# Expert rows reached through a slot-to-token table instead of a row scatter

**Profile.** How to read it: one execution, slowest core, us unless ns; L and a number is a source line. 1 busy time by engine, 2 the same in 40 slices (tenths; PEclk the granted TensorE clock), 3 DMA queues, 4 the chain that set the end, 5 groups by cost and what they waited for, 6 DMA issues and landing times. The chain is left out here.

```text
span 2217.2 us, 37610 instructions
## 1 busy us (share of the span) xinstructions
PE 1738.1 (78%) x9298; PEld 1238.6 (56%) x9299; DVE 1146.7 (52%) x2918; ACT 1049.3 (47%) x3034; POOL 1106.3 (50%) x1614
## 2 busy tenths in 40 slices
PE   6599999899899899999989999863002877777893
PEld 4366666666566566656656666652002666665773
DVE  4456666565666566666656665548201333333446
ACT  2366566566656666665656566530000222222353
POOL 2656565565566565655655565513773000126426
PEclk7699999999999999999999999875556999999997
DMA  4111112121112112111211211101223555668734
GB/s 162 40 43 53 48 45 57 26 68 50 33 49 63 39 39 74 31 47 44 54 46 46 59 45 47 39 2 43 104 104 116 175 175 172 200 202 258 220 119 121
DMA packets 248181, 186.23 MB, mean 84 GB/s; under 512 B 120752, under 2 KB 221360, under 8 KB 247728
## 3 DMA queue, kind: packets, MB, share of 16 engines
q1 hardware_dynamic: 208048, 125.27, 20.0%
q0 software_dynamic: 12288, 33.57, 4.9%
q10 hardware_dynamic: 27648, 25.18, 3.3%
HBM read 95.34 MB, written 88.61 MB: 83 GB/s over the span
## 5 line engine op out<-in xcount | busy, mean ns | idle before, releaser
L1639 PE MATMUL ps<-cst,xr 128*128 128x128 f32 x384 | 80.2, 292 | 220.4 <-DMA xr<-pairs 219.9
L1672 PE MATMUL ps<-we,xeT 128*128 x768 | 215.2, 405 | 31.1 <-issue 20.6
L1575 POOL DMA_INDIRECT early<-pairs,idx x80 | 75.8, 948 | 325.5 <-DMA pairs<-yr 291.5
L1196 POOL TENSOR_TENSOR gm<-cst,sc 128x512 f32<-128x512 f32 x64 | 78.5, 1246 | 258.9 <-DVE sc L941 258.9
L1217 POOL TENSOR_TENSOR tmp<-Zb 64x14 f32<-64x14 f32 (+6 forms) x448 | 168.7, 377 | 64.0 <-DMA Zb<-blocks_in 30.9
L1220 POOL TENSOR_TENSOR Zb<-Zb,tmp 64x14 f32<-64x14 f32 (+6 forms) x448 | 173.2, 387 | 35.1
L1672 PEld LDWEIGHTS ps<-we,xeT 128*128 128x128 f32 x768 | 151.7, 203 | 65.7 <-issue 40.9
L1639 PEld LDWEIGHTS ps<-cst,xr 128*128 128x128 f32 x384 | 48.8, 149 | 248.7 <-DMA xr<-pairs 235.8
L925 DVE SCALAR_TENSOR_TENSOR yc<-raw,pkq,yc 128x512 f32<-128x512 f32 x192 | 170.1, 886 | 11.1 <-ACT yc L693 7.2
L1730 DVE COPY xeT<-ps 128x256 f32<-128x256 f32 x192 | 80.5, 419 | 183.6 <-PE ps L1639 183.3
L402 PE MATMUL proj<-xT,wv 128*128 128x512 f32 x256 | 169.0, 798 | 0.0
(11 more groups left out here) (218 smaller groups left out, 4297.8 us busy)
## 6 DMA issues: line engine op xcount, KB each, us to landing
pairs<-zeros SPq DMA_DIRECT2D x24, 1024.0 KB, 4.5
xr<-pairs SPq DMA_DIRECT2D x192, 128.0 KB, 2.7
we<-w_e SPq DMA_DIRECT2D x64, 384.0 KB, 3.3
pairs<-yr ACTq DMA_DIRECT2D x192, 128.0 KB, 2.6
blocks_in<-LT SPq DMA_DIRECT2D x64, 256.0 KB, 2.3
XT<-blocks_out SPq DMA_DIRECT2D x128, 64.0 KB, 2.4
XTp<-blocks_out SPq DMA_DIRECT2D x128, 32.0 KB, 2.0
wkq<-w_kq SPq DMA_DIRECT2D x8, 256.0 KB, 2.7
```

The lines of the kernel that those rows point to most:

```text
L1196: pt_(gm[:, g].rearrange("p (v c) t -> p v c t", v=2), uinc.unsqueeze(1).unsqueeze(1).to_broadcast([P, 2, 2, P]), src.unsqueeze(3).to_broa ...
L1639: m = nc.tensor.transpose(PS[u % 2][:, k * P:(k + 1) * P], xr[u % U][:, k * P:(k + 1) * P], ident)
L1672: m = nc.tensor.matmul(PS[2 + u % 2][:, 0:2 * INTER], xeT[u % 2][:, k * P:(k + 1) * P], we[:, bass.ds(at[k], 2 * INTER)], start=k == 0, st ...
```

**Starting point.**

- median of three runs: 2208.96 us
- profiled execution, its time / its span: 2219.14 us / 2217.2 us
- granted TensorE clock, mean of the span: 0.871
- routing up to the slot numbers `idx`: to about 1527 us
- scatter to `pairs`, up to the first tile's transposes: about 1527 to 1698 us
- expert loop, 192 tiles: about 1698 to 2150 us
- last gathers, sum, norm, store: about 2150 to 2217 us
- TensorE / VectorE / ScalarE / GpSimd busy: 78% / 52% / 47% / 50%

**Task.**

```python
x = layernorm(x + attention(x))                      # x: 2048 tokens x 256
probs = softmax(x @ gate_w.T)                        # 2048 x 64
topk_w, topk_idx = top_k(probs, 8)
combine = (one_hot(topk_idx, 64) * topk_w[..., None]).sum(1)
for e in range(64):
    h = silu(x @ w1[e].T) * (x @ w3[e].T)            # inner width 128
    out += combine[:, e, None] * (h @ w2[e].T)
x = layernorm(x + out)
```

**Change tried.** The scatter goes. From each slot number the kernel takes the high part (slot // 128, the tile) and the low part (slot % 128). For each of the 128 columns of `idx` it makes two one-hot matrices over 128 partitions, one 192 wide that holds the token's number, on VectorE, and one 128 wide, in turn on VectorE and on ScalarE; TensorE multiplies them and sums all 128 products in one PSUM bank, which then holds the token of each slot (0 in a padded slot). The normalised rows go once to DRAM (`tokens`). In the expert loop GpSimd gathers the rows of each tile through the table into a ring of 64 tiles, which lies in the memory of `early`; the early results are gathered behind them, as the ring comes free. The combine weights `wj`, before computed in the routing block, are computed in the loop in 96 steps, and TensorE's and VectorE's loops are unrolled.

```diff
+HOTS = 4
+XRING = 8 * U
 # routing block, sync engine
+                for t in range(NT):
+                    sp.wait_ge(x1d, t + 1)
+                    sp.dma_start(toks[t * P:(t + 1) * P, :], acc[:, t, :]).then_inc(x1_st, 16)
 # routing block, GpSimd
-                pool.wait_ge(idxd, 1)
-                for t in range(NT):
-                    for j in range(TOPK):
-                        nc.gpsimd.indirect_dma_start(out=xs, out_offset=bass.IndirectOffsetOnAxis(idx[:, t, j:j + 1].bitcast(U32), 0),
-                                                     in_=acc[:, t, :], in_offset=None).then_inc(scat, 16)
-                pool.wait_ge(scat, 16 * NT * TOPK)
 # routing block, ScalarE
+                for n in range(0, NT * TOPK, 2):
+                    if n >= HOTS:
+                        act.wait_ge(hot_p, n - HOTS + 1)
+                    nc.scalar.activation(apart[n // 2 % 2], cst[:, C_IOTA:C_IOTA + P], ACT.Square, bias=lo_n[:, n:n + 1]).then_inc(hot_a, 1)
+                    act.wait_ge(hot_a, n + 1)
+                    nc.scalar.activation(hot_lo[n % HOTS], apart[n // 2 % 2], ACT.Relu, scale=-1.0, bias=1.0).then_inc(hot_a, 1)
 # routing block, TensorE
+                for n in range(NT * TOPK):
+                    pe.wait_ge(slotd, HOT_AT + n + 1)
+                    if n % 2 == 0:
+                        pe.wait_ge(hot_a, n + 2)
+                    nc.tensor.matmul(LB[0][:, 0:XT_TILES], hot_lo[n % HOTS], hot_hi[n % HOTS], start=n == 0, stop=n == NT * TOPK - 1).then_inc(hot_p, 1)
 # routing block, VectorE
+                for n in range(NT * TOPK):
+                    if n >= HOTS:
+                        dve.wait_ge(hot_p, n - HOTS + 1)
+                    a = ts(hot_hi[n % HOTS], cst[:, C_IOTA:C_IOTA + XT_TILES], hi_f[:, n:n + 1], cst[:, C_TOK + n // TOPK:C_TOK + n // TOPK + 1], ALU.is_equal, ALU.mult)
+                    if n % 2:
+                        a = ts(hot_lo[n % HOTS], cst[:, C_IOTA:C_IOTA + P], lo_f[:, n:n + 1], None, ALU.is_equal)
+                    a.then_inc(slotd, 1)
+                dve.wait_ge(hot_p, NT * TOPK)
+                nc.vector.tensor_copy(tok_i, LB[0][:, 0:XT_TILES])
 # expert loop, sync engine
-                    wait(sp, trd, (turn, u - U), 1)
-                    sp.dma_start(xr[u], xs[bass.ds(tile * P, P), :]).then_inc(x_in[u], 16)
 # expert loop, GpSimd
+                for tile in range(XT_TILES):
+                    turn, u = tile // U, tile % U
+                    if tile >= XRING:
+                        wait(pool, trd, (turn - XRING // U, u), 1)
+                    if turn:
+                        pool.wait_ge(x_in[u], 16 * turn)
+                    nc.gpsimd.indirect_dma_start(out=early[:, tile % XRING, :], out_offset=None, in_=toks,
+                                                 in_offset=bass.IndirectOffsetOnAxis(tok_i[:, tile:tile + 1].bitcast(U32), 0)).then_inc(x_in[u], 16)
                 for n in range(NT * EARLY):
+                    if n >= NT * EARLY - XRING:
+                        last = XT_TILES - XRING + early_at(n)
+                        wait(pool, trd, (last // U, last % U), 1)
 # expert loop, TensorE and VectorE (one step of wj a tile, over a quarter of the tokens)
-                run_turns(pe, step)
+                for tile in range(XT_TILES):
+                    step((tile // U, tile % U), first=tile == 0, last=tile == XT_TILES - 1)
+                    # VectorE only:
+                    if 1 <= tile <= 3 * NG * TOPK:
+                        pick_weight(tile - 1)
```

More of the change, by code:

```diff
@@ L40 @@
 C_U = C_TAU + 2
-NCONST = C_U + 8
+C_IOTA = C_U + 8
+C_TOK = C_IOTA + 192
+NCONST = C_TOK + 16
 NE, TOPK, INTER = 64, 8, 128
@@ L57 @@
 LATE_TILES = 4
+HOT_AT = 4
+HOTS = 4
+XRING = 8 * U
+assert XRING <= NT * EARLY <= XT_TILES - XRING
 assert NT % LNG == 0
 UBITS = U.bit_length() - 1
-assert XT_TILES % U == 0 and XT_TILES <= 2 * P and U == 1 << UBITS and UBITS * U <= 24 and NCONST == C_U + U
+assert XT_TILES % U == 0 and XT_TILES <= 2 * P and U == 1 << UBITS and UBITS * U <= 24 and C_IOTA == C_U + U and C_TOK == C_IOTA + XT_TILES and NCONST == C_TOK + NT
 ZROWS = 4
@@ L1301, in _, with experts @@
                 t_scale(LAST, g)
-def experts(nc, cst, acc, gate_t, w_e, xs, out):
+def experts(nc, cst, acc, gate_t, w_e, toks, xs, out):
     with ExitStack() as ctx:
@@ L1345, in experts @@
         wj = sb("wj", TOPK, NT)
-        early = sb("early", NT, EARLY, HID)
+        early = sb("early", NT * EARLY, HID)
+        tok_i = sb("tok_i", XT_TILES, dt=I32)
+        hi_i, lo_i = sb("hi_i", NT * TOPK, dt=I32), sb("lo_i", NT * TOPK, dt=I32)
+        hi_f, lo_f, lo_n = sb("hi_f", NT * TOPK), sb("lo_f", NT * TOPK), sb("lo_n", NT * TOPK)
+        hot_hi = [sb(f"hot_hi{i}", XT_TILES) for i in range(HOTS)]
+        hot_lo = [sb(f"hot_lo{i}", P) for i in range(HOTS)]
+        apart = [sb(f"apart{i}", P) for i in range(2)]
         late = [sb(f"late{i}", LATE, HID) for i in range(LATE_TILES)]
@@ L1353, in experts @@
         we = sb("we", U * WCOL)
-        xr = [sb(f"xr{i}", HID) for i in range(U)]
         yr = [sb(f"yr{i}", HID) for i in range(U)]
@@ L1363, in experts @@
         in_gw, ln_stats, ln_var, ln_eps, ln_root, x1d = (sem(n) for n in ("in_gw", "ln_stats", "ln_var", "ln_eps", "ln_root", "x1d"))
[L1364 to L1369, removed]
+        rt, rte, lg, mxd, sub, ex, smd, prd, topd, pick = (
+            sem(n) for n in ("rt", "rte", "lg", "mxd", "sub", "ex", "smd", "prd", "topd", "pick"))
+        prid, pfd, cntd, tl, cumd, bsd, posd, slotd, cmpd, ecd, ebd, eidd, x1_st = (
+            sem(n) for n in ("prid", "pfd", "cntd", "tl", "cumd", "bsd", "posd", "slotd", "cmpd", "ecd", "ebd", "eidd", "x1_st"))
+        wjd, hot_a, hot_p = sem("wjd"), sem("hot_a"), sem("hot_p")
         moved = [sem(f"moved{i}") for i in range(RING)]
@@ L1379, in _ @@
                 sp.dma_start(gw, gate_t).then_inc(in_gw, 16)
+                for t in range(NT):
+                    sp.wait_ge(x1d, t + 1)
+                    sp.dma_start(toks[t * P:(t + 1) * P, :], acc[:, t, :]).then_inc(x1_st, 16)
+                sp.wait_ge(x1_st, 16 * NT)
             @block.gpsimd
@@ L1409, in _ @@
                 exponentials(1)
+                for n in range(0, NT * TOPK, 2):
+                    if n == 0:
+                        act.wait_ge(slotd, 4)
+                    if n >= HOTS:
[3 more added lines that the diff above has]
+                    nc.scalar.activation(hot_lo[n % HOTS], apart[n // 2 % 2], ACT.Relu, scale=-1.0, bias=1.0).then_inc(hot_a, 1)
             @block.tensor
@@ L1434, in _ @@
                     pe.wait_ge(prid, HT * (i + 1))
+                    if i:
+                        nc.tensor.matmul(CB[:, 0:NE], allones, prior[:, NT, :], start=True, stop=True).then_inc(cntd, 1)
                     nc.tensor.matmul(PF[i], before, picked[:, 8 * i:8 * i + 8, :].rearrange("p t e -> p (t e)"), start=True, stop=False)
                     nc.tensor.matmul(PF[i], allones, prior[:, 8 * i:8 * i + 8, :].rearrange("p t e -> p (t e)"), start=False, stop=True).then_inc(pfd, 1)
-                nc.tensor.matmul(CB[:, 0:NE], allones, prior[:, NT, :], start=True, stop=True).then_inc(cntd, 1)
                 pe.wait_ge(ecd, 2)
@@ L1483, in _ @@
                     for t in range(HT * i, HT * (i + 1)):
-                        nc.vector.max(v8[:, t, :], probs[:, t, :]).then_inc(v8d, 1)
+                        nc.vector.max(v8[:, t, :], probs[:, t, :]).then_inc(topd, 1)
                     for t in range(HT * i, HT * (i + 1)):
-                        dve.wait_ge(v8d, t + 1)
-                        nc.vector.match_replace(eq[:, t, :], v8[:, t, :], probs[:, t, :], -1.0).then_inc(repd, 1)
-                    dve.wait_ge(repd, HT * (i + 1))
+                        dve.wait_ge(topd, HT * i + t + 1)
+                        nc.vector.match_replace(eq[:, t, :], v8[:, t, :], probs[:, t, :], -1.0).then_inc(topd, 1)
+                    dve.wait_ge(topd, 2 * HT * (i + 1))
                     ts(picked[:, half_of, :], eq[:, half_of, :], 0.0, None, ALU.is_lt).then_inc(pick, 1)
@@ L1524, in _ @@
                 dve.wait_ge(posd, 3 + NT)
-                ts(idx, p8, 1.0, None, ALU.subtract).then_inc(idxd, 1)
+                ts(idx, p8, 1.0, None, ALU.subtract).then_inc(slotd, 1)
+                dve.wait_ge(slotd, 1)
+                flat = idx.rearrange("p t j -> p (t j)")
+                ts(lo_i, flat, P - 1, None, ALU.bitwise_and)
+                ts(hi_i, flat, P.bit_length() - 1, None, ALU.logical_shift_right).then_inc(slotd, 1)
+                dve.wait_ge(slotd, 2)
+                nc.vector.tensor_copy(hi_f, hi_i)
+                nc.vector.tensor_copy(lo_f, lo_i).then_inc(slotd, 1)
+                dve.wait_ge(slotd, 3)
+                ts(lo_n, lo_f, -1.0, None, ALU.mult).then_inc(slotd, 1)
+                for n in range(NT * TOPK):
[5 more added lines that the diff above has]
+                    a.then_inc(slotd, 1)
                 dve.wait_ge(ebd, 1)
```

(38 more changed lines are left out.)

**Effect.** Change in run time: -8.1%.

The changed kernel takes 2031.24 us, the median of four runs (2022.57 to 2040.53), against 2204.68 us for the kernel before (four runs): a ratio of 0.9194, 95% interval 0.9151 to 0.9237, or 173 us less. The profiled execution took 2027.33 us.

A forecast was written before the change was run, and what follows sets the result against it. GpSimd's scatter was taken to bound the stage before the expert loop, and stalls and waits for rows to lengthen TensorE's loop: 2209 - 89 (stage) - 65 (loop) = 2055 us, range 2020 to 2115.

The forecast's parts named there:

- 89 us saved by the forecast: Between slot numbers and expert loop: 171 us with the scatter become 82 us with the table, 89 us saved.
- The scatter sets the stage's end, at 1.27 us an issue: some 171 us: Between slot numbers and expert loop: GpSimd alone sets the end, 128 issues of 0.965 us, 0.30 us ahead of each.
- The table takes about 70 us, as VectorE needs 1.0 us for two columns: One-hot columns in the scatter's place: VectorE needs about 1.0 us a pair, 64 us in all; 70 us taken.
- TensorE needs 0.39 us a column and its clock rises under steady work: Products of the one-hot columns: 0.39 us each, 0.78 at the lower clock, 50 to 100 us; clock expected to rise.
- 12 us for the table's copy, the last reductions and the first gather: Between the last one-hot columns and the expert loop: these steps take 12 us on top of the 70 us.
- 65 us from the loop, since gathers at 1.27 us outrun the tiles and the waits for rows go: Expert loop: 450 us fall to 385 us, as some 50 us of waits for xr go.
- The stalls at a turn's start stay in part: Expert loop: the stalls at the start of each turn remain in part; no size of their own given.
- VectorE's 0.4 us more on 96 tiles costs something: Expert loop: VectorE gets 0.4 us more work on 96 tiles; in the slower case its added work costs 40 us.
- The weight loads come nearer to being the limit: Expert loop: weight loads come nearer to setting the pace; no size given, counted within the 385 us.
- GpSimd's early picks start later but fit: Expert loop: GpSimd's early picks start later but fit into the loop's last third; no size given.

**Why the prediction was right in its sum, and where its steps missed.**

The forecast was 2055 us (2020 to 2115) and faster; measured were 2031 us. The main cause of the outcome is the row scatter that went: GpSimd needed 128 issues of 0.965 us with some 0.3 us ahead of each, and the expert loop could not begin before the last had landed. From the slot numbers to the first tile's transposes it took 171.0 us before and 62.8 after, 108 of the 173 us saved; with the scatter put back beside the table the stage took 174.2 us and the kernel 2147.67 us. The other 66 us come from the expert loop, 442.3 to 376.4 us, where the row loads left the sync engine's queue. Of the 24 us between forecast and result, 19 lie in the stage of the scatter (89 us saved by the forecast, 108 measured), 1 in the loop, and 4 in the kernel before, which the forecast took at 2209 us and which measured 2204.68.

- *The scatter sets the stage's end, at 1.27 us an issue: some 171 us.* Right, by the trace and by the run with the scatter put back.
- *The table takes about 70 us, as VectorE needs 1.0 us for two columns.* Mis-sized: 52.4 us from the first column to the last product, one pair every 0.78 us in the steady part. The step that failed took a VectorE instruction's duration for its rate. In back-to-back work each instruction began before the one ahead had ended: 0.38 + 0.38 + 0.29 us of durations in 0.78 us. The trace of the kernel before had it too: 16 `max` instructions of 0.21 us each stood in 2.12 us. In the Trainium skill, the page "Vector Engine (DVE) Microarchitecture Reference", section 5.2 "Measured stream behaviour on trn2", gives 1.0417 ns a column and about 75 ns an instruction after overlap. By these figures a pair of 192 + 192 + 128 columns is estimated at 0.76 us, and the trace's 0.78 us agrees.
- *TensorE needs 0.39 us a column and its clock rises under steady work.* The clock rose as forecast: it was granted at 0.85 in the stretch from 1500 to 1550 us, where it had been 0.53 before. The 0.39 us was a little high. In the steady part, two of TensorE's instructions begin 0.16 us apart where neither waits, so a column's product needs 0.33 us. Only the mean distance, with the waits for VectorE in it, is 0.19 us. So VectorE set the pace. The exception is the first 5 us: the clock was still 0.51, TensorE's instructions began 0.32 us apart, and a pair took 1.28 us.
- *12 us for the table's copy, the last reductions and the first gather.* About 9.5 us: the last product began at 1561.3 us, the first transposes at 1570.8.
- *65 us from the loop, since gathers at 1.27 us outrun the tiles and the waits for rows go.* The size was right (65.9), and the waits went (54 us to under 7, the first gathers). That the size agrees is in part luck: the sum had no figure for the new waits for weights, 28.9 us, and none for TensorE's matmuls, which took 456 us in the loop instead of 472, at a granted clock of 1.00 in most stretches where it had been 0.84 to 0.98. And outrunning the tiles was not what counted. In the kernel before the sync engine issued 192 row loads and 64 weight loads and, for each tile, read registers and branched; it waited for other engines only 8.9 us in 442. It was the loop's slowest member. With the same eight row buffers and only the row loads moved to ScalarE's queue, the loop fell to 359.7 us and the kernel took 0.9644 of its time, although a row load landed no sooner after its issue (3.2 us in the median, 2.7 before). The step that failed is the cause of the waits: the prediction had them but did not ask which queue was late. In the Trainium skill, "Trainium Kernel Development and Optimization", section "Key Constraints", says that DMAs from several queues share the same engines and that issuing from several "only saves the sequencer's issue time"; that is what was saved here, and it was worth 83 us of loop.
- *The stalls at a turn's start stay in part.* They fell from 20.6 us to 3.2 us, but had cost nothing: with TensorE's and VectorE's loops unrolled alone the kernel took 1.0011 of its time (0.9989 to 1.0033), as the time went into longer waits for rows. A wait that only takes the place of a wait for a slower engine costs nothing.
- *VectorE's 0.4 us more on 96 tiles costs something.* It did not show: TensorE waited 3.4 us for VectorE's copy of the rows in the whole loop, and its clock was 1.00 in the stretches from 1600 to 1750 us.
- *The weight loads come nearer to being the limit.* Right, though without a figure: TensorE waited 28.9 us for them. A third of that has a reason that the prediction lacked. The 32 empty tiles at the table's end all name token 0, so 32 gathers read one row of 1 KB 4096 times. While they ran, the traffic fell to 145 and 177 GB/s at a DMA share of 0.97 and 1.00, weights came up to 5.4 us late, and TensorE's clock fell behind the stalls. With the same number of gathers sent to other rows the loop fell by another 19 us to 357.2, the kernel to 0.9103 of the time before. The waits for weights fell to 19.1 us, none over 1.6 us; those remain.
- *GpSimd's early picks start later but fit.* Right: the last one starts at 1943.5 us, 3.7 us before the last down product, and the stage behind the loop is 1.3 us longer.

So the ring of 64 tiles brought the loop nothing that eight buffers, loaded from a freer queue, did not also bring (357.4 us with the loops unrolled as well). Whether eight would do for GpSimd's gathers was not tried. The gathers are there because the table needs them; that they also took the row loads off the sync engine is, by the run with the loads moved, what shortened the loop. What keeps the loops at about 357 us, 44 above 192 tiles of 1.63 us, was not tried. The traces give a hint: with other rows for the empty tiles TensorE still waits 19.1 us for weights, and the sync engine, which now issues nothing but weights, still waits for others only 24.2 us in 357.

**What to carry to other kernels.**

When a consumer waits for a DMA, look at the issuing engine's own waits before you deepen the buffers: an issuer that hardly ever waits (here 8.9 us in 442) may be the limit, and moving some of its issues to another queue may then be worth more than deeper buffers. Price a run of short VectorE instructions by the distance of their starts in a steady stretch, not by their durations. A mean distance is an engine's own rate only if the engine did not wait in between: TensorE's 0.19 us held waits for VectorE, and its own was 0.16. Where an index table has padding, see what address the padding names: thousands of reads of one row are not free.

**What the runs showed of the hardware.**

Gathers that read the same 1 KB row of DRAM in all 128 places kept the DMA engines at a share of 0.97 to 1.00 at 145 to 177 GB/s; a packet of that queue took 0.43 us, against 0.16 us where the rows differed, at 236 to 256 GB/s. The harm spread to another queue: the median weight load of 384 KB landed in 10.8 us there instead of 4.9. Why one row is slow was not taken further.

The scatter and the one-hot columns ran side by side at a loss of about a tenth for VectorE: with GpSimd issuing scatters throughout, its columns took 57.0 us from first to last start instead of 51.2. In the steady part two pairs of three began 0.91 to 0.95 us apart instead of 0.78. GpSimd's mean issue took 0.98 us instead of 0.965. What slowed VectorE was not tried.
